# The first attention in one block with the rest, its second LayerNorm half beside other work, and the Hadamard products of the down weights ahead of the FFN units

**Profile.** The page is one execution under the profiler, slowest core; times in us unless marked ns, Lnnn a source line. Parts: engine busy times, 40 slices in busy tenths (PEclk is TensorE's granted clock), DMA queues, the critical chain, the costliest instruction groups (busy, mean ns, idle before and its releaser), DMA issues. The chain is left out here.

```text
span 353.3 us, 6892 instructions; the slowest of 8 cores (349.6 to 353.3 us)
## 1 busy us (share of the span) xinstructions
PE 328.4 (93%) x2226; PEld 273.7 (77%) x2226; DVE 235.3 (67%) x734; ACT 209.7 (59%) x548; POOL 164.7 (47%) x210
## 2 busy tenths in 40 slices
PE   1679999999999999999999999899999899998993
PEld 1669879698787978879697877777898776768993
DVE  2466889888897988989854024274356777743985
ACT  2075888969788897878965200374514788812430
POOL 2534345177576586656120101028855797410431
PEclk9957999999999999999999999999999999999999
DMA  7109901111000000100000000400353114000000
GB/s 222 60 3 321 275 2 45 32 46 32 0 8 26 2 32 0 33 0 2 31 3 0 3 0 0 150 1 0 121 170 94 51 61 121 0 2 0 4 2 30
DMA packets 6515, 17.51 MB, mean 50 GB/s; under 512 B 1488, under 2 KB 2128, under 8 KB 6096
## 3 DMA queue, kind: packets, MB, share of 16 engines
q1 hardware_dynamic: 6480, 17.07, 15.8%
HBM read 16.81 MB, written 0.26 MB: 48 GB/s over the span
## 5 line engine op out<-in xcount | busy, mean ns | idle before, releaser
L513 ACT ACTIVATE a_probs<-bank,a_nmax 128x256 f32<-128x256 f32 (+3 forms) x128 | 66.8, 530 | 11.8 <-DVE a_nmax L596 9.5
L596 DVE CUSTOM_DVE_ANT_0 bank<-bank,mask_rows 128x256 f32<-128x256 f32 (+3 forms) x128 | 60.9, 508 | 11.9 <-PE bank L352 11.6
L352 PE MATMUL bank<-a_k_t,a_q_t 128*128 128x256 f32 (+2 forms) x256 | 63.6, 358 | 1.1 <-DVE a_q_t L626 0.6
L521 ACT COPY a_probs_t<-bank 128x512 f32<-128x512 f32 x64 | 36.6, 589 | 26.0 <-PE bank L368 25.7
L317 PE MATMUL bank<-a_w_qkv,x_t 128*128 128x384 f32 x192 | 43.1, 365 | 8.9 <-DVE a_w_qkv L634 7.2
L368 PE MATMUL bank<-ident,a_probs 128*128 128x128 f32 x320 | 50.0, 276 | 0.0
L317 PEld LDWEIGHTS bank<-a_w_qkv,x_t 128*128 128x128 f32 x192 | 35.6, 205 | 10.6 <-issue 8.0
L352 PEld LDWEIGHTS bank<-a_k_t,a_q_t 128*128 128x128 f32 x256 | 40.4, 198 | 4.1 <-issue 2.1
L713 POOL TENSOR_TENSOR a_qk<-a_q_cos,a_q_sin 128x320 f32<-128x320 f32 x32 | 27.9, 872 | 32.6 <-DVE a_q_sin L588 32.3
L368 PEld LDWEIGHTS bank<-ident,a_probs 128*128 128x128 f32 x320 | 39.2, 142 | 4.9 <-ACT a_probs L513 1.3
L388 PE MATMUL bank<-a_probs_t,a_v 128*64 128x512 f32 (+3 forms) x256 | 38.0, 439 | 0.8 <-ACT a_spread L525 0.7
(11 more groups left out here) (162 smaller groups left out, 635.6 us busy)
## 6 DMA issues: line engine op xcount, KB each, us to landing
a_w_raw<-in_w_qkv SPq DMA_DIRECT2D x8, 384.0 KB, 4.2
w_raw<-in_w_experts SPq DMA_DIRECT2D x5, 512.0 KB, 3.6
a_ug_raw<-in_w_ug SPq DMA_DIRECT2D x8, 256.0 KB, 2.8
a_w_out<-in_w_o SPq DMA_DIRECT2D x1, 2048.0 KB, 13.4
raw_room<-in_w_experts SPq DMA_DIRECT2D x4, 512.0 KB, 5.7
down<-in_w_dp SPq DMA_DIRECT2D x1, 1024.0 KB, 5.2
raw_room<-in_w_qk SPq DMA_DIRECT2D x1, 1024.0 KB, 5.9
a_o_t<-in_x_cols SPq DMA_DIRECT2D x1, 512.0 KB, 3.9
```

The lines of the kernel that those rows point to most:

```text
L352: mm = pe.matmul(s_bank[c][:, col:col + wide], q_t[:, h, t * P:(t + 1) * P], k_t[m][:, 0:wide], start=(m == 0 and (t, col) == tiles[0]), s ...
L513: e = act.activation(probs[:, h % 2, PROB_AT[t]:PROB_AT[t] + w], s_bank[c][:, col:col + w], ACT.Exp, bias=nmax[:, h % 2, s:s + 1], scale=- ...
L521: act.copy(probs_t[:, h, 512 * c:512 * (c + 1)], t_bank[c][:]).then_inc(taken[c], 1)
L596: m = dve.tensor_tensor_reduce(at, at, mask_rows[:, T - (t + 1) * P:], -1.0, -MASKED, ALU.add, ALU.min, nmax[:, h % 2, s:s + 1])
```

**Starting point.**

- time, median of 3 runs: 354.74 us (354.33 to 355.38)
- the profiled execution: 355.09 us
- its span, slowest core (core 5): 353.3 us
- the other cores' spans: 349.6 to 352.3 us
- PE busy: 328.4 us, 93% of the span
- DVE busy: 235.3 us, 67%
- ACT busy: 209.7 us, 59%
- POOL busy: 164.7 us, 47%
- PE busy from 218.80 to 224.00 us: 3.44 of 5.20 us
- PE busy from 224.00 to 250.00 us: 26.00 of 26.00 us

**Reference program.**

```python
# layer 0, attention: 32 query heads, 8 key/value heads of 64, RoPE, causal
x = _layernorm(x + softmax(mask(q @ k.T * scale)) @ v @ Wo)
# layer 0, FFN, INTER = 1024
h = fwht(x * SU_ug) / SCALE
up, gate = h @ W_up.T * (Wscale_ug[:INTER] * SCALE), h @ W_gate.T * (Wscale_ug[INTER:] * SCALE)
h = fwht(silu(gate) * up * SU_dp) / SCALE
x = _layernorm(x + h @ W_down.T * (Wscale_dp * SCALE))
# layer 1: attention with 16 heads of 16, then 8 experts (top 2) and a shared expert
```

**Patch.** The first attention becomes a function whose engine programs are called in the one block, ahead of the FFN's; the meeting of all engines is gone, and waits on its semaphores sums0 and normed_a0 stand in its place. The turning of half 0 is put in the middle of the last tile's output product. The rest of half 0 is taken between the variance and the norming of half 1. The four mix_down products and their rounding stand ahead of the units: two before half 1 is turned, two behind its mixing. The first halves of units 1 and 0 stand together, and a unit's products with the rest of x come last. The loads for layer 1 wait for the sums.

```diff
-        with ExitStack() as st:
+        def first_attention(st):
...
-            with nc.Block() as block:
-                @block.sync
-                def _(sp):
+            def sync(sp):
...
-                put_out(3, OUT_CHUNKS // 4).then_inc(out_done, 1)
-
+                put_out(3, OUT_CHUNKS // 4, OUT_CHUNKS * 5 // 8)
                 pe.wait_ge(normed, TT // 2)
                 turn_in(pe, 0)
+                put_out(3, OUT_CHUNKS * 5 // 8).then_inc(out_done, 1)
                 pe.wait_ge(small_in, 16 * SMALL)
                 mix_in(pe, 0, xs)
...
                 for n in range(2):
-                    norm_rows(dve, n, x_all, add, sums, 2 * n, stats_done, var_ready, rstd_ready, normed)
+                    norm_rows(dve, n, x_all, add, sums, 2 * n, stats_done, var_ready, rstd_ready, normed,
+                              (lambda: rest_in(dve, 0)) if n else None)
...
+            return sync, tensor, scalar, vector, gpsimd, xs
+
+        with ExitStack() as room:
+            a0_sync, a0_tensor, a0_scalar, a0_vector, a0_gpsimd, a0_xs = first_attention(room)
...
             def sync(sp):
                 n_qk = KC * 2 * G1 * P
+                sp.wait_ge(sums0, TT)
                 sp.dma_start(a1_raw[:, 0:n_qk], w_qk1).then_inc(a1_in, 16)
...
             def tensor(pe):
-                turn_in(pe, 1)
-
...
                 def hide(u, lo=0, hi=T):
-                    pe.wait_ge(ff_x_ready, KC * hi // HALF)
+                    pe.wait_ge(ff_rounded, KC * hi // HALF)
                     after(pe, product_ready, u - 1)
                     for dst, first, done in ((gate_bank, INTER, gate_done), (up_bank, 0, up_done)):
-                        terms = [(s, m, kc) for s, m in TERMS for kc in range(KC)]
+                        terms = [(s, m, kc) for s, m in BY_WEIGHT for kc in range(KC)]
                         at = slice(first + u * P, first + (u + 1) * P)
                         for s, m, kc in terms:
+                            if m and kc == 0:
+                                pe.wait_ge(ff_x_ready, KC * hi // HALF)
                             mm = pe.matmul(dst[u % 2][:, lo:hi], ug[s][:, kc, at], x_t[m][:, kc, lo:hi],
...
+                pe.wait_ge(ug_split, UG_STEPS)
+                mix_down(0)
+                pe.wait_ge(sums0, TT - 1)
+                mix_down(1)
+                pe.wait_ge(normed_a0, TT)
+                turn_in(pe, 1)
+                pe.wait_ge(ff_x_ready, KC)
+                hide(1, 0, HALF)
                 hide(0, 0, HALF)
                 mix_in(pe, 1, xs)
-                hide(1, 0, HALF)
+                mix_down(2)
+                mix_down(3)
                 for u in range(MT):
                     hide(u, HALF if u < 2 else 0)
-                    if u < MT // 2:
-                        mix_down(u)
...
             def scalar(act):
+                round_down(0)
+                round_down(1)
                 scale_in(act, 1, xs)
                 round_in(act, 1)
+                round_down(2)
+                round_down(3)
...
                     if u:
                         round_hidden(u - 1)
-                    if u < MT // 2:
-                        round_down(u)
...
             def vector(dve):
-                for n in range(2):
-                    rest_in(dve, n)
+                rest_down(0)
+                rest_down(1)
+                rest_in(dve, 1)
+                rest_down(2)
+                rest_down(3)
...
-                    if u < MT // 2:
-                        rest_down(u)
...
             @block.tensor
             def _(pe):
+                a0_tensor(pe)
                 f0_tensor(pe)
                 a1_tensor(pe)
                 f1_tensor(pe)
```

More of the change, by code:

```diff
@@ L120, in build @@
         zeros_ready = sem("zeros_ready")
+        sums0, normed_a0 = sem("a0_sums"), sem("a0_normed")
         passed, own_dve, own_pool = sem("passed"), sem("own_dve"), sem("own_pool")
@@ L268, in build @@
             pv_done, o_ready = asem("pv_done"), asem("o_ready")
[L269 to L270 removed]
+            out_done, stats_done, var_ready, rstd_ready = (
+                asem(n) for n in ("out_done", "stats_done", "var_ready", "rstd_ready"))
+            sums, normed = sums0, normed_a0
             LAST = G0 - 1
[L273 to L789 removed]
@@ new lines, in tensor, with project_terms, project, turn_qk @@
+            def tensor(pe):
+                def project_terms(i, t, terms):
+                    for s, m in terms:
+                        for kc in range(KC):
+                            mm = pe.matmul(project_bank(i, t)[:, 0:COLS], x_t[s][:, kc, t * P:(t + 1) * P], w_qkv[m][:, i % RING, kc, :],
+                                           start=(s, m, kc) == (*TERMS[0], 0), stop=(s, m, kc) == (*TERMS[-1], KC - 1))
+                    return mm
+                def project(i, t):
+                    if t == 0:
+                        pe.wait_ge(w_split, i + 1)
+                        pe.wait_ge(q_t_ready, i * HEADS)
+                    pe.wait_ge(v_read, i * TT + t)
+                    project_terms(i, t, TERMS).then_inc(projected, 1)
+                def turn_qk(i, n):
+                    pe.wait_ge(qk_ready, i * TT + TT)
+                    at = HEADS if n == 0 else 2 * (n - 1)
+                    if n == 2:
+                        pe.wait_ge(v_read, i * TT + TT)
+                    elif i:
+                        pe.wait_ge(taken[n], (i - 1) * HEADS + 3)
+                    for t in range(TT):
+                        src = qk[:, t, at:at + 2, :].rearrange("p h r -> p (h r)")
+                        mm = pe.transpose(qk_bank[n][:, t * P:(t + 1) * P], src, ident[:])
+                    mm.then_inc(qk_turned[n], 1)
+                def score(i, h, c):
+                    pe.wait_ge(k_t_ready, i + 1)
+                    pe.wait_ge(q_t_ready, i * HEADS + h + 1)
+                    after(pe, exped[c], i * HEADS + h)
+                    tiles = SCORE_BANKS[c]
+                    for t, col in tiles:
+                        wide = max((t + 1) * P, NARROW)
+                        for m in range(2):
+                            mm = pe.matmul(s_bank[c][:, col:col + wide], q_t[:, h, t * P:(t + 1) * P], k_t[m][:, 0:wide],
+                                           start=(m == 0 and (t, col) == tiles[0]), stop=(m == 1 and (t, col) == tiles[-1]))
+                    mm.then_inc(scored[c], 1)
+                def turn(i, h, c):
+                    for b in EXPS_FOR[c]:
+                        pe.wait_ge(exped[b], i * HEADS + h + 1)
+                    if h == HEADS - 1 and i < LAST:
+                        if c == 0:
+                            pe.wait_ge(k_t_ready, i + 2)
+                        if c == 1:
+                            pe.wait_ge(q_t_ready, (i + 1) * HEADS + 2)
+                    after(pe, taken[c], i * HEADS + h)
+                    for kt, col in TURN_BANKS[c]:
+                        for t in range(kt, TT):
+                            mm = pe.transpose(t_bank[c][:, col + (t - kt) * P:col + (t - kt + 1) * P],
+                                              probs[:, h % 2, PROB_AT[t] + kt * P:PROB_AT[t] + (kt + 1) * P], ident[:])
+                    mm.then_inc(turned[c], 1)
+                def spread_rinv(i, n):
+                    pe.wait_ge(widened, i * 2 + n + 1)
+                    after(pe, o_ready, i * 2 + n)
+                    for t in range(TT):
+                        mm = pe.transpose(pv_bank[:, t * P:(t + 1) * P], wide_rinv[:, STAT_AT[t]].rearrange("p h r -> p (h r)"), ident[:])
+                    mm.then_inc(spread_out, 1)
+                def pv(i, n):
+                    for c in range(CHUNKS):
+                        pe.wait_ge(taken[c], i * HEADS + 2 * n + 2)
+                    pe.wait_ge(v_ready, i * TT + TT)
+                    pe.wait_ge(spread_ready, i * 2 + n + 1)
+                    for kt in range(TT):
+                        for h in (2 * n, 2 * n + 1):
+                            at = (h % 2) * DH
+                            mm = pe.matmul(pv_bank[at:at + DH, kt * P:T], v[:, kt, :],
+                                           probs_t[:, h, TURN_AT[kt]:TURN_AT[kt] + (TT - kt) * P],
+                                           start=(kt == 0), stop=(kt == TT - 1))
+                    mm.then_inc(pv_done, 1)
+                def put_out(t, lo, hi=OUT_CHUNKS):
+                    if lo == 0:
+                        pe.wait_ge(out_in, 16)
+                        pe.wait_ge(*((q_t_ready, G0 * HEADS) if t == 0 else (exped[t - 1], G0 * HEADS)))
+                    pe.wait_ge(o_ready, hi)
+                    for k in range(lo, hi):
+                        mm = pe.matmul(out_bank[t][:, 0:D], o_t[:, k, t * P:(t + 1) * P],
+                                       w_out[:, k, :], start=(k == 0), stop=(k == OUT_CHUNKS - 1))
+                    return mm
+                pe.wait_ge(x_rounded, 1)
+                pe.wait_ge(w_rounded, 1)
+                for t in range(TT + 1):
```

(232 more changed lines are left out.)

484 lines of the change are left out of this document (143 added, 341 removed).

**Effect.** Run time stayed within half a per cent, down by 0.49%.

The changed kernel took 353.48 us (median of 11 runs, 352.32 to 353.94), the kernel before beside it 355.2 us (11 runs). The ratio is 0.9951, 95% interval 0.9936 to 0.9965. The two intervals just touch, so the gain is best read from the traces, where it is the same on every core. The ratios leave out the few executions in which cores of one die, at a lower clock, took over 30 us longer.

A forecast was written before the change was run, and what follows sets the result against it. TensorE was taken to bound the kernel where the change acts. Its pauses sum to 1.76 us, of which 0.8 to 0.9 us was to remain after unit 7's wait for GpSimd; forecast 353.8 us, range 352.5 to 355.0.

The forecast's parts named there:

- 0.86 + 0.72 + 0.18 = 1.76 us: TensorE's pauses ahead of half 0's mixing, between the blocks and ahead of the first unit, summed; not all would arrive.
- two mix_down products last about as long as the norming of half 1: Between the blocks: two products of 0.86 us each cover the 0.72 us pause, even with half 0's rest in the norming.
- the first pause: TensorE's 0.86 us ahead of the mixing of half 0, waiting for ScalarE's scaling; the last output product's rest covers it.
- the meeting of all engines as a pause to be covered: Between the blocks, where the engines meet: 0.72 us of TensorE pause, to be covered by two mix_down products.
- unit 7 would wait for GpSimd: At unit 7, behind GpSimd's 5.73 us split: a wait of 1.0 us or a little more, leaving 0.8 to 0.9 us.
- the split would start 0.5 to 1 us sooner: GpSimd's split of layer 1's weights gains only some 0.5 to 1 us, as ScalarE's rounding of unit 2 follows unit 3.
- unit 2 starts at about the same time as before: At unit 2 on TensorE: 1.76 us won, but two mix_down products of 1.72 us put ahead of it.
- The rival: Split no sooner, half 1's norming later than covered, joined programs waiting where the meeting was: about 355.3 us; no chance given.

**Why the prediction was right, and where it was off.**

The changed kernel took 353.48 us, 1.72 us less than the kernel before beside it. The traces give 1.05 us of that to the change on every core; the rest is put down to the scatter of the start. The main cause of the gain is that TensorE's pauses at the seam between the first attention and the FFN, 0.86 us, 0.72 us and 0.18 us, are gone, and the main cause that it is no larger is that GpSimd's split of layer 1's weights (one subtraction of 128x2560, 5.70 us) became the limit of the last unit. Counted on each core from VectorE's sum of the attention's tile 2, the tanh of unit 7 comes at 33.87 us in place of 34.92 us, 1.05 us sooner, and the end 1.03 us sooner. This distance from the sum to the tanh is called the mark below. In the changed kernel, GpSimd's split cut in two, with nothing else changed, gave a mark of 32.92 us.

- **The prediction put the gain at the seam at 0.86 + 0.72 + 0.18 = 1.76 us.** The mechanism was right: in the trace of the changed kernel the mixing of half 0, two mix_down products, the turning of half 1 and the first unit follow on TensorE without a pause. The terms were too small. A row's bracket counts from the modelled end of the last matmul, and here it was less than what covering the pause gave. From start to start, the mixing of half 0 comes 3.71 us behind the sum in place of 4.75 us, 1.04 us sooner where the term was 0.86 us; with the last output product whole again, a pause of 0.87 us made the next product 1.10 us later. The first unit starts 7.58 us behind the sum with two mix_down products of together 1.73 us ahead of it, and 8.23 us behind it without them before: 2.38 us are won up to there. With GpSimd's split in halves in both kernels, 1.90 us are left at the mark (34.82 - 32.92). Of the 0.48 us between, 0.22 us is a new pause ahead of unit 2, and 0.26 us I can't assign.
- **It said that two mix_down products last about as long as the norming of half 1.** Right. TensorE shows no idle time ahead of the turning, which starts at 221.20 us, just behind the norming (220.41 + 0.73 = 221.14 us). With the mix_down products put back behind the units, TensorE waited there for 1.66 us and the mark was 35.05 us, against 34.92 us in the kernel before: the gain was gone.
- **It said that the first pause is covered by the rest of the last output product.** Right. With that product whole again the pause returned (0.87 us), and the mark was 34.96 us: again the whole gain.
- **It took the meeting of all engines as a pause to be covered.** This step was only half right. In one block, with every order as before, the turning of half 1 came 0.73 us sooner and the mark was 34.32 us, 0.60 us sooner, as the first unit then waited 0.30 us in place of 0.18 us. The norming was ready when TensorE came to the turning, so most of the 0.72 us was the meeting itself and needed no cover. The parts don't add: the join alone gives 0.60 us, the join with all but the mix_down move loses 0.13 us against the kernel before, and the whole gives 1.05 us. Turning half 0 inside the output product and taking its rest first delay the norming of half 1 (6.39 us behind the sum of tile 2, against 5.82 us with the join alone), and only with the mix_down products is that free.
- **It said that unit 7 would wait for GpSimd by 1.0 us or a little more, and that 0.8 to 0.9 us would be left.** The mechanism was right and the sizes close. The row shows a pause of 0.71 us (1.11 us of idle time of the weight load), cutting the split in two was worth 0.95 us, and 1.05 us of the gain was left. In the kernel before, the same edit was worth 0.10 us, so the limit is a new one, made by drawing the units together: VectorE's product of unit 5 waited 2.57 us for the rest of unit 3, 1.75 us before. It also said that the split would start 0.5 to 1 us sooner; it started 1.03 us sooner (24.20 us behind the sum of tile 2, 25.23 us before). The Trainium skill, page "Trainium Architecture — The Big Picture", section "The five engines, in one table", advises against streaming elementwise work on GpSimd as twice as slow as VectorE; the trace agrees for the shape here, 1.30 us for a subtraction of 128x512 against VectorE's 0.69 us (mix_down's rest).
- **It said that unit 2 starts at about the same time as before, and did not name the wait ahead of it.** Unit 2 starts 17.20 us behind the sum, 17.06 us before. With the second halves of units 0 and 1 side by side, unit 2 comes before VectorE's product of unit 0 is done, and TensorE waits 0.22 to 0.27 us.
- **The rival, about 355.3 us, did not come.** GpSimd's split did start sooner, the two products covered the norming, and TensorE waits nowhere at the seam where the meeting stood.
- **The forecast was 353.8 us, and 353.48 us was measured, 1.72 us below the kernel before.** Of that, 1.05 us is the change by the traces of every core, 0.3% of the time, at the border between two of the prediction's outcomes (faster by over 0.3%, 0.42; within 0.3%, 0.46). That the two times lie within 0.3 us of each other is in part luck: the forecast started from 354.74 us and took off 0.9 us, while the kernel before took 355.2 us in the measurement. The remaining 0.67 us is most likely scatter of the starting stage, which is not shown for these very runs: measured again, the same two kernels differed by 0.24% and not by 0.49%, and the traces show the same program entering the seam at 213.01 us in one run and at 214.88 us in the other (medians of the cores). Only the slowest of 8 cores counts, so such a start on one core is enough to move the time.

**What to carry to other kernels.**

Where TensorE pauses at a seam, work that sits in its steady stretch and depends on nothing there can fill the pause; but each such move takes slack from the engines that kept pace with that stretch, so look there for the longest single instruction in front of a small one that others await, and cut it in two. Here this gave 0.95 us, and the two halves take 2.95 and 2.94 us in place of 5.70 us. Moves that make a seam's chain longer, like turning one half inside a product, are worth something only together with the work that covers them: tried without it, they cost more than they gave (a mark of 35.05 us, against 34.32 us for the kernel joined into one block and nothing more). When the starting stage scatters by more than the effect, count from an event behind the start on every core: here this resolved 0.1 us where the times resolved about 0.5 us.

**What the runs showed of the hardware.**

The granted clock of TensorE fell in the starting stage on some cores and not on others, in one execution of one program. On core 2 of the second measurement of the changed kernel it was 0.50, the lower level of 1.2 GHz, from 20 to 30 us, after TensorE had been busy for 1.59 us of the 4 us before; on core 3 it was 1.00, that is 2.4 GHz, in the same stretch, after 1.25 us of busy time in those 4 us. The first took 2.89 us longer up to the sum of tile 2 (195.87 - 192.98); no run changed the clock alone, so that it is the clock that costs this is argued from the windows, where TensorE was busy for 8.36 us of 10 us with 30 records on the one core and for 6.63 us with 43 on the other. The Trainium skill, page "TensorE: Matmul & The Clock Gate", section "What's actually happening", says that only these two levels occur; the trace agrees with it here, 0.50 and 1.00, where a window's 0.70 can be a mean over both. How busy TensorE was before does not tell the cores apart: core 1 of the same execution was busy for only 1.10 us from 16 to 20 us at a granted clock of 1.00, and was granted 0.74 from 20 to 30 us. What decides which core falls stays open; no run here was made for it.

One float32 subtraction of 128x2560 on GpSimd took 5.70 us, and its two halves of 128x1280 took 2.95 and 2.94 us, 0.19 us more together.
